# Row maxima turned on VectorE, shifts loaded in four pieces, second pass 19 heads behind the first

### What does this kernel compute?

```python
# x: 16 sequences of 256 tokens, 128 wide; 16 heads of 8; float32
q = x @ Wq + bq
latent = x @ Wl + bl
k, v = latent @ Wk + bk, latent @ Wv + bv
scores = einsum('bihd,bjhd->bhij', q, k) * 8 ** -0.5
out = einsum('bhij,bjhd->bihd', softmax(scores), v) @ Wo + bo
x = layernorm(x + out)
# then 8 experts, each takes its 1024 best tokens (top_k of sigmoid(x @ Wg)),
# gelu(rows @ W1 + b1) @ W2 + b2, times the gate, added back to the tokens
x = layernorm(x + experts(x))
```

### What was edited?

The row maxima are laid out so that the maxima of a group fill one column of a 128x32 tile. VectorE's 32x32 block transpose turns the whole tile in place of TensorE's transpose and the negating copy; the minus sign moves into the constant row of `k_stack` (-1 in place of 1). A shift row is loaded by four transfers, one for each block of 32 partitions. `row_max` has two buffers in place of four. The second pass runs 19 heads behind the first in place of 14, and all work tied to its end (`AFTER_PV`) moves with it.

```diff
--- before.py
+++ after.py
@@ -46,11 +46,10 @@
 
 
 ALL_HEADS = BATCHES * HEADS
-LEAD = 14
+LEAD = 19
 AFTER_PV = LEAD + HEADS + 2
 
 PREP_AT = {"xT": -6, "k": -4, "q": -1, "v": 25, "xg": 18}
-MAX_AT = 5
 TAIL_AT = {"norm": 3, "oT": 6, "y": 10}
 STATS_AT, RAW_AT = 12, 2
 SLOTS, LOAD_X_AT = 3, 4
@@ -63,8 +62,6 @@
     for p in range(1, PAIRS):
         for job, step in PREP_AT.items():
             at.setdefault(PREP_STEPS * (p - 1) + (step if p > 1 else max(step, 0)), []).append((job, p))
-    for m in range(BATCHES * NG):
-        at.setdefault(NR * m + MAX_AT, []).append(("max", m))
     for b in range(BATCHES):
         for job, step in TAIL_AT.items():
             at.setdefault(HEADS * b + AFTER_PV + step, []).append((job, b))
@@ -151,8 +148,8 @@
 
         q_stack = sb("q_stack", [P, SLOTS, NR, NG, SEQ], F32R)
         k_stack = sb("k_stack", [P, 2, NG, 2, SEQ], F32R)
-        row_max = sb("row_max", [P, NG, 2 * NR])
-        shift_t = sb("shift_t", [2 * NR, NG, P], F32R)
+        row_max = sb("row_max", [P, 2, 2 * NG, NR])
+        shift_t = sb("shift_t", [P, NR, 32])
         probs = sb("probs", [P, 8, 2 * SEQ])
         oT_raw = sb("oT_raw", [P, 2, SEQ])
         den = sb("den", [P, 2 * HEADS])
@@ -186,6 +183,7 @@
         second_full, exp_done = sem("second_full"), sem("exp_done")
         v_ready, pv_done, o_copied = sem("v_ready"), sem("pv_done"), sem("o_copied")
         den_done, stats_done = sem("den_done"), sem("stats_done")
+        maxima_turned, maxima_cleared = sem("maxima_turned"), sem("maxima_cleared")
         indices_set, linked_step = sem("indices_set"), sem("linked_step")
         wg_summed, wg_centred = sem("wg_summed"), sem("wg_centred")
         w_turned, w_copied, g_made, g_kept = sem("w_turned"), sem("w_copied"), sem("g_made"), sem("g_kept")
@@ -341,9 +339,11 @@
             def load_shift(m):
 
                 b, r = divmod(m, NR)
-                copied_out(sp, ("max", m))
-                sp.dma_start(q_stack[32 * r:32 * r + 1, b % SLOTS, r].rearrange("p g i -> p (g i)").bitcast(F32),
-                             shift_t[:, r].bitcast(F32)).then_inc(shift_in[r], 16)
+                sp.wait_ge(maxima_turned, m + 1)
+                row = q_stack[32 * r:32 * r + 1, b % SLOTS, r].rearrange("p g i -> p (g i)").bitcast(F32)
+                row = row.rearrange("p (c q x) -> p c q x", q=4, x=32)
+                for q in range(4):
+                    sp.dma_start(row[:, :, q], shift_t[32 * q + r:32 * q + 32:NR, r]).then_inc(shift_in[r], 16)
 
             def load_w1(e, side):
                 sp.dma_start(w1_buf[:, side], W1[e]).then_inc(w1_in[side], 16)
@@ -400,7 +400,7 @@
             g.memset(ones[:], 1.0).then_inc(consts_set, 1)
             g.memset(eps_col[:], EPS).then_inc(consts_set, 1)
             g.memset(probs[:, 0:2], 0.0).then_inc(zeros_set, 1)
-            g.memset(probs[0:4 * NR, 2:4], 1.0).then_inc(zeros_set, 1)
+            g.memset(probs[0:4 * NR, 2:4], -1.0).then_inc(zeros_set, 1)
             g.memset(v_ones[:], 0.0).then_inc(hi_done, 1)
             pool.wait_ge(hi_done, 2)
             for i in range(2):
@@ -727,9 +727,6 @@
                     for c in range(4):
                         o = bank[:, c * D:(c + 1) * D]
                         mm = t_.matmul(o, xT[:, c * P:(c + 1) * P], wv_x, start=True, stop=True)
-                elif job == "max":
-                    pe.wait_ge(first_free, NR * (n + 1))
-                    mm = t_.transpose(bank[0:2 * NR, 0:P], row_max[:, n % NG], ident[:])
                 elif job == "norm":
                     pe.wait_ge(o_copied, n + 1)
                     for i in range(2):
@@ -775,7 +772,7 @@
                 r, gg = divmod(head, NG)
                 ring, side = b // 2 % 2, b % 2
                 if gg == 0:
-                    pe.wait_ge(shift_in[r], 16 * (b + 1))
+                    pe.wait_ge(shift_in[r], 4 * 16 * (b + 1))
                 if u == 0:
                     pe.wait_ge(g_kept, 1)
                 if u >= 2:
@@ -1065,6 +1062,8 @@
         def _(dve):
             v = nc.vector
             v.memset(bl_col[LATENT:LATENT + 1], 1.0).then_inc(latent_one, 1)
+            v.memset(row_max[:], 0.0).then_inc(maxima_cleared, 1)
+            dve.wait_ge(maxima_cleared, 1)
             v.memset(q_stack[:, 0].bitcast(F32), 0.0).then_inc(padding_set, 1)
             dve.wait_ge(weights_in, 16 * N_WEIGHTS)
             for nat, perm in ((wq_nat[:], wq[:]), (wk_nat[:], wk[:]), (bias_rows[:, 0], bias_perm[:, 0]),
@@ -1091,22 +1090,18 @@
 
                 m, r = divmod(u, NR)
                 dve.wait_ge(first_full, u + 1)
-                if r == 0 and m >= NG:
-                    made(dve, ("max", m - NG))
-                v.tensor_reduce(row_max[:, m % NG, 2 * r:2 * r + 2], ps_first[:, u % 3].rearrange("p (i j) -> p i j", i=2),
+                if r == 0 and m >= 2:
+                    dve.wait_ge(maxima_turned, m - 1)
+                v.tensor_reduce(row_max[:, m % 2, 2 * r:2 * r + 2, m % NR].unsqueeze(2), ps_first[:, u % 3].rearrange("p (i j) -> p i j", i=2),
                                 AX, ALU.max).then_inc(first_free, 1)
 
             def evacuate(job, n):
 
-                if job not in ("max", "norm", "y", "xg"):
+                if job not in ("norm", "y", "xg"):
                     return
                 made(dve, (job, n))
                 bank = bank_of((job, n))
-                if job == "max":
-                    if n >= NG:
-                        dve.wait_ge(shift_in[n % NG], 16 * (n // NG))
-                    ins = v.tensor_scalar(shift_t[:, n % NG], bank[0:2 * NR, 0:P], -1.0, None, ALU.mult)
-                elif job == "norm":
+                if job == "norm":
 
                     raw = bank.rearrange("p (x c) -> p x c", c=32)[:, :, 0:2 * (DH + 1)].rearrange("p x (h c) -> p x h c", h=2)
                     dens = den[:].rearrange("p (x h) -> p x h", h=2)
@@ -1127,6 +1122,13 @@
                                           bo_g[:].unsqueeze(1).to_broadcast([P, 4, EXPERTS]), ALU.add)
                 ins.then_inc(job_free[NUMBER[(job, n)] % 2], 1)
 
+            def turn_maxima(m):
+
+                dve.wait_ge(first_free, NG * (m + 1))
+                if m >= NR:
+                    dve.wait_ge(shift_in[m % NR], 4 * 16 * (m // NR))
+                v.transpose(shift_t[:, m % NR], row_max[:, m % 2].rearrange("p c s -> p (c s)")).then_inc(maxima_turned, 1)
+
             def take_stats(b):
 
                 copied_out(dve, ("y", b))
@@ -1175,6 +1177,8 @@
                     evacuate(job, n)
                 if step < ALL_HEADS:
                     take_maxima(step)
+                    if step % NG == NG - 1:
+                        turn_maxima(step // NG)
                 b, k = divmod(step - AFTER_PV - STATS_AT, HEADS)
                 if k == 0 and 0 <= b < BATCHES:
                     take_stats(b)
```

### What did one profiled run look like?

The page is one execution under the profiler, slowest core; times in us unless marked ns, Lnnn a source line. Parts: engine busy times, 40 slices in busy tenths (PEclk is TensorE's granted clock), DMA queues, the critical chain, the costliest instruction groups (busy, mean ns, idle before and its releaser), DMA issues.

```text
span 612.2 us, 9860 instructions
## 1 busy us (share of the span) xinstructions
PE 484.4 (79%) x3664; PEld 353.9 (58%) x3664; DVE 334.5 (55%) x882; ACT 277.4 (45%) x519; POOL 285.8 (47%) x330
## 2 busy tenths in 40 slices
PE   6428899999999999989984767748999998989000
PEld 4226677777667777767752655425767665757000
DVE  3637686877768787868844778811224232132145
ACT  2102666666566666656664751703433242333006
POOL 5364442627244352721000003654688888878740
PEclk9656999999899999999997797659999999999655
DMA  3555453533616353541040046111334343343364
GB/s 90 129 159 108 137 138 90 136 127 94 168 42 169 88 126 102 108 137 38 2 136 5 2 125 160 32 47 32 66 59 55 66 73 57 67 53 30 30 145 137
DMA packets 55836, 54.55 MB, mean 89 GB/s; under 512 B 14475, under 2 KB 47214, under 8 KB 54894
## 3 DMA queue, kind: packets, MB, share of 16 engines
q0 software_dynamic: 27280, 37.02, 28.0%
q1 hardware_dynamic: 25146, 15.26, 9.1%
q10 hardware_dynamic: 3364, 1.66, 0.9%
HBM read 29.86 MB, written 23.72 MB: 88 GB/s over the span
## 4 chain that ended last, share of the span: by engine, by line
PE 52%; DMA 12%; DVE 10%; another core or an unknown queue 9%; POOL 6%; ACT 6%; issue 3%; ACTq 0%; SPq 0%; DVEq 0%; POOLq 0%
PE banks L798 9%; PE banks L784 9%; PE banks L768 7%; DMA q_stack<-shift_t 6%; PE banks L1014 5%; PE banks L999 4%; DMA q_split<-q_lo 4%; PE banks L1039 2%; POOL summed L539 2%; PE banks L732 1%; PE banks L737 1%; DVE hT L1301 1%; PE banks L972 1%; PE banks L723 1%
## 5 line engine op out<-in xcount | busy, mean ns | idle before, releaser
L623 ACT ACTIVATE probs<-banks 128x512 f32<-128x512 f32 x256 | 145.0, 599 | 114.7 <-PE banks L784 110.9
L1096 DVE TENSOR_REDUCE row_max<-banks 128x2 f32<-128x512 f32 x256 | 165.0, 685 | 21.1 <-PE banks L768 19.9
L768 PE MATMUL banks<-k_stack,q_stack 128*128 128x256 f32 x512 | 120.6, 322 | 16.4 <-DMA q_stack<-q_split 16.4
L784 PE MATMUL banks<-q_stack,k_stack 128*128 128x256 f32 x512 | 109.1, 296 | 6.6 <-DMA q_stack<-shift_t 5.4
L539 POOL DMA_INDIRECT summed<-v_ones,index x56 | 88.8, 1585 | 27.6 <-issue 14.9
L768 PEld LDWEIGHTS banks<-k_stack,q_stack 128*128 128x128 f32 x512 | 82.8, 201 | 24.6 <-issue 20.8
L784 PEld LDWEIGHTS banks<-q_stack,k_stack 128*128 128x128 f32 x512 | 79.5, 192 | 16.3 <-ACT probs L623 9.6
L455 POOL DMA_DIRECT2D q_stack<-q_split x64 | 35.0, 553 | 92.6 <-PE banks L784 80.3
L671 ACT ACTIVATE hT<-banks,b_cols 128x512 f32<-128x512 f32 x56 | 36.0, 688 | 77.6 <-PE banks L999 65.2
L798 PE MATMUL banks<-probs,v_ones 128*32 128x256 f32 x1024 | 69.6, 390 | 0.7 <-ACT probs L623 0.7
L529 POOL DMA_INDIRECT taken<-x_table,index x56 | 56.5, 1009 | 27.8 <-issue 15.2
(11 more groups left out here) (243 smaller groups left out, 713.9 us busy)
## 6 DMA issues: line engine op xcount, KB each, us to landing
q_stack<-q_split POOLq DMA_DIRECT2D x64, 128.0 KB, 3.0
k_stack<-k_split POOLq DMA_DIRECT2D x7, 1024.0 KB, 6.7
k_split<-k_hi POOLq DMA_DIRECT2D x16, 256.0 KB, 5.3
q_split<-q_hi POOLq DMA_DIRECT2D x16, 256.0 KB, 7.2
w_buf<-in_L_ffn_W SPq DMA_DIRECT2D x14, 256.0 KB, 3.3
x_table<-rows SPq DMA_DIRECT2D x1, 2176.0 KB, 16.1
k_split<-k_lo POOLq DMA_DIRECT2D x8, 256.0 KB, 10.8
q_split<-q_lo POOLq DMA_DIRECT2D x8, 256.0 KB, 10.5
```

The costliest lines, as they stand in the source:

```text
L623: s.activation(probs[:, NR * (m % 2) + r], ps_second[:, head % 2], ACT.Exp, scale=SCALE).then_inc(exp_done, 1)
L768: mm = t_.matmul(ps_first[:, u % 3, i * SEQ:(i + 1) * SEQ], q_stack[:, b % SLOTS, r, gg, i * P:(i + 1) * P], k_stack[:, ring, gg, side], s ...
L784: mm = t_.matmul(ps_second[:, u % 2, j * SEQ:(j + 1) * SEQ], k_stack[:, ring, gg, side, j * P:(j + 1) * P], q_stack[:, b % SLOTS, r, gg], ...
L1096: v.tensor_reduce(row_max[:, m % NG, 2 * r:2 * r + 2], ps_first[:, u % 3].rearrange("p (i j) -> p i j", i=2), AX, ALU.max).then_inc(first_ ...
```

### What were the times without the change?

| | |
|---|---|
| time, median of 3 runs | 610.18 us (609.51 to 610.89) |
| the profiled execution's own time | 613.92 us |
| its span | 612.2 us |
| first and last matmul of the first pass (L768) | 41.1 and 309.5 us |
| first and last matmul of the second pass (L784) | 51.3 and 322.5 us |
| busy over the span: TensorE, VectorE, ScalarE, GpSimd | 484.4, 334.5, 277.4, 285.8 us |
| mean granted TensorE clock | 0.894 |
| shift transfer: issues, median on the queue (L345) | 64, 0.632 us |
| transpose of the maxima (L732), copy to `shift_t` (L1108) | 64 each |

### Did it help?

Run time went up by 1.2%.

The change made the kernel slower: 620.29 us (615.89 to 622.34, 10 runs) against 612.63 us of the kernel before (10 runs, the three of the table before the change among them), a ratio of 1.0122 with a 95% interval of 1.0088 to 1.0156. That is 7.7 us more, where 11 us less had been forecast.

A forecast was written before the change was run, and what follows sets the result against it. The prediction took TensorE's own order of work as the bound (47.89 of 50 us filled). It summed 610.2 - 6.7 - 1.5 - 6 + 2 = 598.0, and said 599 us, 8 times in 10 between 593 and 606 us.

The forecast's parts named there:

- the loads of q and k: Loads for the attention stage: start five heads later, some fourteen heads before they are needed; no wait expected.
- The way to the slower side that the forecast named: k and q loads, behind GpSimd's splitting, about 3 us late in seven pairs: 21 us cost, 619 us; slower 0.08.
- a longer fill and drain: Five more heads of first passes alone at the start and second passes alone at the end: 2 us lost.
- The 64 transposes on TensorE: Small transposes leaving TensorE, counted at 0.1 us each though one lasts 0.27 us: 6 us saved.
- TensorE's waits for shifts: Second pass waiting for shifts that have not landed: all six waits should go, 6.7 us saved.
- The stretch at the lower clock: Slow stretch after the 1.32 us shift wait at 160.95 us: should go, about 1.5 us saved.
- the four small loads: Four shift transfers a group in place of one: more issue time on SyncE, which has room; no cost in the sum.
- VectorE's 36.3 us of waiting for the transposes: VectorE no longer waits for TensorE's transposes; mostly idle time of an engine that isn't the limit, given nothing.

### Why was the prediction wrong?

The main cause of the slowdown is the lag of 19 heads, and in it one order of work on GpSimd. ScalarE empties the bank of each v projection only after GpSimd has copied the v before it. GpSimd made that copy behind four loads of q, and those wait for a store of q that GpSimd can only issue after the second pass has released an earlier slot. With the second pass five heads later the store was issued 10.7 us ahead of the v projection in place of 15.7, it took 10.4 us to land, and the copy came late: ScalarE waited 16.6 us in 7 waits, where it had waited 2.5 us in one. With the copy put ahead of the q loads and nothing else altered, the changed kernel took 613.35 us, 1.0007 times the kernel before, in place of 1.0122 times: 7 us of the loss of 7.7 by the medians. The two profiled executions differ by 3.3 us only, as waits of up to 1.3 us cost nothing and waits of 2.3 us cost 0.8 us each; where the rest of the 7 us lies is open.

- The forecast said that the loads of q and k would start five heads later and that nothing would wait. This step failed. It looked at the right engine, GpSimd, and at its loads alone. For the loads it held: no pair of the changed kernel waits on TensorE for q or k. What stood behind them in GpSimd's order, the copy of v, was left out. The way to the slower side that the forecast named (k and q late by 3 us in seven pairs, 21 us of cost, 619 us) had the engine and the count right, and the wrong victim. That 619 us is close to the 620.29 measured is luck: the waits were 16.6 us and cost about 7.
- The lag was booked at 2 us for a longer fill and drain. Alone, on the kernel before, it cost 18.8 us (631.38 us), and the runs show three causes: the late copy of v, the maxima's transpose ahead of the product with v (a plain group of four heads takes 3.64 us, and 3.37 us with the transpose one step later, behind the product), and the gate's product of x, which no longer stands ahead of the norm job and so no longer covers TensorE's wait for ScalarE's output copy. How the 18.8 us divide among them stays open, since they act on one another: moving the transpose back behind the product gave at most 5 us, not clear of noise, while the waits for the copy of v grew from 12.1 to 21.8 us. The last cause takes 0.9 us a pair in the changed kernel: with the gate's product moved ahead of norm again, on top of the earlier copy of v, a pair took 33.2 us in place of 34.1, and the time went from 1.0007 to 0.9932 of the kernel before, 4.6 us. A longer fill is there too: the first output copy of the changed kernel came 4.25 us later (80.03 us against 75.78), which has the first matmul 1.75 us later and the late first copy of v in it.
- The 64 transposes on TensorE were booked at 6 us, 0.1 us each, because TensorE was taken for full on its busy share. That was about twice too much. A plain group takes 3.36 us with the transpose behind the product, and 3.35 us without it. Its length is that of ScalarE's round: four exps in 2.28 us, and 1.08 us idle while the product with v runs and no new scores come. Only the group with the v projection shows a price, 6.16 us with the transpose and 5.78 us without, in two kernels at 14 heads that both load each shift in four pieces. Over the five undisturbed groups of a pair it is 0.43 us, so some 3 us for the eight pairs, an estimate from these groups.
- That TensorE's waits for shifts would go was nearly right: six waits of 6.7 us together became one of 3.3 us, at the start of the attention. The stretch at the lower clock behind one of them went too: behind the wait of 1.32 us at 160.95 us the granted clock was 0.52 from 162 to 165 us, about the lower of the two levels (1.2 GHz), and in the changed kernel it is 1.00 (2.4 GHz) from 60 to 310 us. But the forecast took the four small loads for an issue cost for which SyncE has room, and this failed, as the issues stand one behind the other in front of the landing. The kernel before with four loads in place of one, and nothing else, took 1.0690 times its time, with 41.1 us of waits for shifts; the change with the lag set back to 14 heads took 650.31 us. The last of four loads was there 13.0 to 13.6 us after the shift is made where the single load took 9.8, in the examples read. That is 3.2 to 3.8 us, three to four of the five heads that the lag adds, at some 1.05 us a head. So most of the lag pays for the loads that the change itself splits.
- That VectorE's 36.3 us of waiting for the transposes were worth nothing was right: they turned into waits for the first pass, 59.9 us in all.

With both orders put right, the copy of v and the gate's product, the change is worth 0.68% or some 4 us, where 11 us had been forecast.

### What carries over to other kernels?

When a lag between two passes grows, list every wait that is tied to the late pass, on every engine, and read what stands behind each one in that engine's order; a copy of half a microsecond behind a load can hold the pacing engine. Before counting what an instruction's removal saves, compare two stretches of the trace that differ in it alone, for a busy share of 96% doesn't say that it costs anything; and compare every kind of stretch, as one kind can be free and another not. A transfer split in pieces is priced to the landing of its last piece where the traffic is largest: all the issues, long ones among them, stand in front of it.

### What did the runs show of the hardware that was not expected?

- The four loads of 1 KB did not only land later. Their issues on SyncE took 0.634 us at the median, but up to 5.63 us in the changed kernel at 14 heads and 4.73 us at 19, where the longest issue of the single load was 2.97 us. One of 3.53 us fell in a stretch (125 to 135 us) with the 16 DMA engines 75% busy; that their load holds SyncE was not isolated.
- A store of 256 KB, the last term of q, took 9 to 11 us from issue to landing while other stores and a load of k ran, and the q loads and the copy of v stood behind it on GpSimd. The q loads began 0.6 us after it landed, at 133.12 us in the changed kernel and at 161.84 us in the kernel before, though the trace names the second pass at both places. A wait for two things is put down to one of them.
- A transpose over the whole array right behind the column-tiled product with v added 0.01 us to its plain group, and 0.29 us ahead of it. That the position decides is shown by the run that moved it; ahead of the product some of these transposes also wait for VectorE's maxima (0.34 us), and how much of the 0.29 us that is was not isolated.
